# A DLRM tower on one core: half the gathered groups turned through VectorE and HBM, marks shared with ScalarE, lookups in another place

## The chip, the core and the metric

The kernel runs on one core of a Trainium2 chip. The metric is the device time of one execution in microseconds (us), as the median of a few runs. The program is one launch, with no arithmetic on the host beyond laying out inputs. Engines are called TensorE (PE in the profile; PEld is its weight load), VectorE (DVE), ScalarE (ACT), GpSimd (POOL) and SyncE (SP, which issues most DMAs).

## What is computed

For 2048 samples there are 128 dense features and 26 ids. Each id picks a row of 128 numbers from its own table. The 27 vectors of a sample (the dense one and 26 rows) are multiplied with each other, the 351 products of different vectors follow the dense features, and three layers come after.

```python
e = jnp.stack([tbl_0[ids[:, 0]], ..., tbl_25[ids[:, 25]]], axis=1)
combined = jnp.concatenate([dense[:, None, :], e], axis=1)          # (2048, 27, 128)
interactions = jnp.einsum('bfd,bgd->bfg', combined, combined)
z = jnp.concatenate([dense, interactions[:, TRIU_I, TRIU_J]], axis=1)   # 128 + 351
h = jnp.concatenate([z, dense], axis=1)                             # 607
h = jnp.maximum(h @ W_top1 + b_top1, 0.0)                           # 512
h = jnp.maximum(h @ W_top2 + b_top2, 0.0)                           # 256
y = h @ W_top3                                                      # 1
```

Ten of the tables have 1000 or 1250 rows, the others 12500 or 125000.

## The kernel before, in words

The samples come in 16 tiles of 128, two tiles to a pair, eight pairs. Products of the 27 vectors are taken by TensorE, which needs each vector with its 128 numbers on the partitions: `feats[d, u, sample, feature]`, where u is the even or the odd tile of a pair.

**Gathered features.** Sixteen features of large tables are gathered by GpSimd: one indirect DMA per feature and tile brings 128 rows of 512 bytes into `emb` (line 357), with samples on the partitions. `emb` has three slots, so a gather for tile t waits until tile t - 3 has left its slot (line 352). A gather also waits for a place in TensorE's planned order: `places_of` lists the places of a pair with lengths, and `pace` lets a gather go at most `PACE_LEAD` = 0.7 of a pair ahead of its due place (line 354). TensorE turns the gathered rows: `flip(t, k)` makes four transposes against the identity for group k of four features (line 375) into one of three PSUM banks, and ScalarE copies the bank into `feats` (`keep`, line 567).

**Looked-up features.** The ten small tables lie in SBUF, each split into two parts (`hi`, `lo`). VectorE compares the ids of a pair with row numbers and writes a matrix of ones and zeros, called marks (line 603); TensorE multiplies tables and marks (`look_up`, line 395), which gives the rows already turned, and ScalarE copies them (`keep_looked`, line 650). A table is handled in two halves, so a pair has halves 0 to 19, of 4 chunks (halves 0 to 13) or 5 (14 to 19): 86 marks and 172 matmuls a pair, in five lookup groups of two tables. The buffer of marks holds 28 chunks, seven halves, so VectorE can be at most that far ahead. In pair 0 ScalarE makes the marks of tables 3 and 6: Square of (row number - id), then Relu(1 - square) (lines 718 and 724).

**Products and layers.** `gram(t, part)` takes the products of a tile in four pieces (line 417); it needs all copies into `feats` of its tile. VectorE then lays the products out (`lay_out`: two transposes at line 581, a copy at line 589), TensorE turns them (`pair_rows`, line 428), ScalarE copies them (line 670), and the layers of a pair run in the next pair, in steps between the pieces of gram (lines 446 to 466).

**Order.** Each engine's order is written out by hand, with semaphores between. TensorE does for a pair: lookup groups 0 to 4 (flips of the even tile between groups 2 and 3 in pairs 0 to 2), then `even_gram` (gram of the even tile, layer pieces and the four flips of the odd tile), then `odd_gram` (gram of the odd tile, layer pieces and, from pair 2 on, the four flips of the next even tile). ScalarE and VectorE follow the same order in line. The three PSUM banks are handed round: `turns` lists flips and lookup groups in TensorE's order, and each waits until the bank's user three turns ago has been copied out (`emptied_by`). SyncE loads ids for a pair (line 278) once the marks of the pair before are made, stores results, and loads dense columns (line 287).

## Time and profile before

| | us |
|---|---|
| median of 3 runs (lowest, highest) | 380.72 (379.66, 381.41) |
| the profiled execution, its own time | 382.16 |
| its span, first to last instruction | 379.7 |
| TensorE, VectorE, GpSimd, ScalarE busy in it | 351.1, 257.0, 245.7, 135.6 |
| mean granted TensorE clock, share of full speed | 0.996 |

The profile is one execution with every instruction's start and end. Busy time is the time in which an engine ran an instruction; matmuls overlap in the pipeline. The chain of waits is followed back from the last instruction: at each step to what released it, or to the instruction ahead of it on its engine. A window's row gives the busy time of each engine in that stretch, with its instructions in brackets. "Landing" is the time from a DMA's issue to its semaphore.

### The profile page before, as it was taken

What the parts mean: (1) busy time and instruction counts of PE and PEld (TensorE: products, weight loads), DVE (VectorE), ACT (ScalarE), POOL (GpSimd) and SP (SyncE); (2) the same over time, 40 slices, a digit from 0 to 9 for tenths busy, and PEclk for the clock granted to TensorE, in tenths of its full rate; (3) what the DMA queues carried; (4) which work ended last, traced back from release to release, by engine and by line L of the source; (5) the groups of instructions that cost most, each with busy time, mean ns of one, the idle gap of its engine ahead of it and who ended that gap; (6) DMA issues with size and microseconds to landing.
All of it is one profiled execution on the core that took longest, in us unless ns stands there. A gap on an engine that the chain in (4) does not pass through costs nothing.

```text
span 379.7 us, 14259 instructions
## 1 busy us (share of the span) xinstructions
PE 351.1 (92%) x6336; PEld 316.5 (83%) x6336; DVE 257.0 (68%) x732; ACT 135.6 (36%) x222; POOL 245.7 (65%) x260
## 2 busy tenths in 40 slices
PE   0786988999999997999999999999999999999996
PEld 0675877988799885998899887998889988998886
DVE  2999898914998086980899439990799619991220
ACT  2897222334133342213432244213433243322332
POOL 5777777777777777777777676676677666730000
PEclk9999999999999998999999999999999999999999
DMA  7974522142222322223222311223122312210000
GB/s 230 413 272 126 197 54 60 50 126 55 57 54 72 107 52 63 78 59 119 52 53 56 113 51 52 77 51 119 52 53 51 118 51 53 52 35 3 3 2 2
DMA packets 14014, 31.73 MB, mean 84 GB/s; under 512 B 5389, under 2 KB 6413, under 8 KB 13954
## 3 DMA queue, kind: packets, MB, share of 16 engines
q0 software_dynamic: 8192, 16.79, 16.5%
q1 hardware_dynamic: 5762, 14.04, 10.4%
q8 instruction: 50, 0.82, 0.9%
q14 instruction: 10, 0.08, 0.1%
HBM read 30.81 MB, written 0.01 MB: 81 GB/s over the span
## 4 chain that ended last, share of the span: by engine, by line
PE 73%; DVE 13%; ACT 5%; issue 3%; DMA 3%; POOL 1%; SPq 1%; DVEq 0%
PE flip_ps L395 30%; PE gram_ps L417 12%; DVE marks L603 11%; PE mlp_ps L446 11%; PE flip_ps L375 8%; PE mlp_ps L455 7%; PE mlp_ps L448 4%; DMA feats<-small_rows 2%; ACT marks L718 2%; ACT hi L730 2%; PE pairs_ps L428 1%; POOL emb L357 1%; DMA emb<-tbl,idx 1%; ACT feats L650 1%; DVE dots L581 1%
## 5 line engine op out<-in xcount | busy, mean ns | idle before, releaser
L357 POOL DMA_INDIRECT emb<-tbl,idx x256 | 245.5, 959 | 91.2 <-issue 55.8
L603 DVE TENSOR_SCALAR marks<-id_cols,row_no 125x256 fp32r<-125x256 int16 x672 | 207.0, 385 | 4.4 <-PE flip_ps L395 4.4
L395 PE MATMUL flip_ps<-marks,hi 125*128 125x256 f32 x688 | 169.3, 288 | 14.0 <-DVE marks L603 13.9
L395 PE MATMUL flip_ps<-marks,lo 125*128 125x256 f32 x688 | 165.9, 283 | 0.2 <-issue 0.2
L395 PEld LDWEIGHTS flip_ps<-marks,hi 125*128 125x128 f32 x688 | 131.3, 191 | 17.9 <-issue 15.1
L395 PEld LDWEIGHTS flip_ps<-marks,lo 125*128 125x128 f32 x688 | 131.5, 191 | 0.0
L581 DVE STREAM_TRANSPOSE dots<-gram_ps 128x864 f32<-128x864 f32 (+1 forms) x32 | 25.3, 827 | 97.1 <-PE gram_ps L417 97.1
L650 ACT COPY feats<-flip_ps 128x512 f32<-128x512 f32 x40 | 33.1, 827 | 120.4 <-PE flip_ps L395 117.5
L417 PEld LDWEIGHTS gram_ps<-feats 128*27 128x27 f32 x4096 | 44.5, 104 | 23.3 <-issue 20.4
L567 ACT COPY feats<-flip_ps 128x512 f32<-128x512 f32 x64 | 44.8, 722 | 45.9 <-PE flip_ps L375 45.9
L417 PE MATMUL gram_ps<-feats 128*27 128x27 f32 x4096 | 53.6, 192 | 5.1 <-issue 4.0
L446 PE MATMUL mlp_ps<-xT,w1p_sb 117*128 117x256 f32 (+1 forms) x216 | 47.7, 357 | 0.4 <-ACT y_sb L686 0.4
L375 PE MATMUL flip_ps<-ident,emb 128*128 128x128 f32 x256 | 41.1, 286 | 6.0 <-DMA emb<-tbl,idx 2.6
L678 ACT ACTIVATE hT<-mlp_ps,b_sb 128x256 f32<-128x256 f32 (+1 forms) x54 | 24.3, 451 | 55.5 <-PE mlp_ps L448 35.1
L446 PEld LDWEIGHTS mlp_ps<-xT,w1p_sb 117*128 117x128 f32 x216 | 35.7, 190 | 3.6 <-issue 0.6
L375 PEld LDWEIGHTS flip_ps<-ident,emb 128*128 128x128 f32 x256 | 27.3, 141 | 9.1 <-ACT feats L650 3.1
L455 PE MATMUL mlp_ps<-hT,w_sb 128*128 128x256 f32 (+1 forms) x144 | 31.0, 358 | 0.1
L455 PEld LDWEIGHTS mlp_ps<-hT,w_sb 128*128 128x128 f32 x144 | 24.6, 190 | 2.9 <-issue 0.3
L448 PE MATMUL mlp_ps<-dense_sb,w1d_sb 128*128 128x256 f32 (+1 forms) x72 | 19.8, 356 | 0.0
L448 PEld LDWEIGHTS mlp_ps<-dense_sb,w1d_sb 128*128 128x128 f32 x72 | 13.1, 191 | 1.4
L589 DVE COPY pair_dots<-dots 128x351 f32<-128x351 f32 x16 | 12.4, 778 | 0.5
L670 ACT COPY xT<-pairs_ps 117x384 f32<-117x384 f32 x16 | 8.0, 499 | 8.0 <-PE pairs_ps L428 8.0
(25 smaller groups left out, 67.3 us busy)
## 6 DMA issues: line engine op xcount, KB each, us to landing
emb<-tbl,idx POOLq DMA_INDIRECT x256
id_cols<-ids_in_pairs SPq DMA_DIRECT2D x6, 640.0 KB
feats<-small_rows SPq DMA_DIRECT2D x5, 512.0 KB, 7.5
id_cols<-ids_in_pairs SPq DMA_DIRECT2D x4, 256.0 KB, 6.0
dense_sb<-dense_columns SPq DMA_DIRECT2D x4, 256.0 KB, 9.2
w1p_sb<-w_pairs SPq DMA_DIRECT2D x1, 702.0 KB
hT<-small_rows SPq DMA_DIRECT2D x1, 640.0 KB, 12.4
w1p_sb<-small_rows SPq DMA_DIRECT2D x1, 640.0 KB, 14.7
```

Source lines behind the costliest of these rows:

```text
L357: nc.gpsimd.indirect_dma_start(emb[:, v, (f - 1) * P:f * P], None, tables[order[f - 1]][:, :], bass.IndirectOffsetOnAxis(ap=idx[:, t, orde ...
L375: last = nc.tensor.transpose(flip_ps[:, m % FLIP_BANKS, (f - 1) % GROUP, :], emb[:, v, (f - 1) * P:f * P], ident[:, :])
L395: last = nc.tensor.matmul(flip_ps[:, m % FLIP_BANKS, 2 * (s % 2):2 * (s % 2) + 2, :], part[s][0:R[s], half * x + c, :], marks[0:R[s], MARK ...
L417: last = nc.tensor.matmul(gram_ps[QUAD * j:QUAD * j + F, n, 0:F], row, row, start=True, stop=True)
L446: nc.tensor.matmul(bank, w1p_sb[0:CHUNK, c, q * P:(q + 1) * P], xT[0:CHUNK, c, tiles_of, :], start=(c == 0), stop=False)
L448: last = nc.tensor.matmul(bank, w1d_sb[:, q * P:(q + 1) * P], dense_sb[:, i % DENSE_PAIRS, of], start=False, stop=True)
L455: last = nc.tensor.matmul(bank, w2_sb[:, c, (q - H1C) * P:(q - H1C + 1) * P], h1T[:, c, of], start=(c == 0), stop=(c == H1C - 1))
L567: copy(feats[:, u, :, 1 + GROUP * k:1 + GROUP * k + n], flip_ps[:, m % FLIP_BANKS, 0:n, :].rearrange("d f p -> d p f")).then_inc(s_kept[u], 1)
L581: nc.vector.transpose(dots[:, g0 * QUAD:(g0 + n) * QUAD].rearrange("p (g f) -> p g f", f=QUAD), gram_ps[:, :, 0:n].rearrange("p n g -> p g ...
L603: last = nc.vector.tensor_scalar(marks[0:R[s], MARKS_AT[h] + c, :], id_cols[0:R[s], s, :], row_no[0:R[s], s, half * x + c:half * x + c + 1 ...
L650: nc.scalar.copy(feats[:, :, :, f:f + n], flip_ps[:, m % FLIP_BANKS, 0:2 * n, :].rearrange("d (f u) p -> d u p f", u=2)).then_inc(s_found, 1)
L678: nc.scalar.activation(h[:, c, of], mlp_ps[:, q % 2, of], ACT.Relu, bias=b[:, c:c + 1]).then_inc(s_act, 1)
```

## The change

From tile 4 on, groups 0 and 1 of each tile go another way. VectorE transposes the group in blocks of 32 x 32 into a staging buffer (`block`), SyncE writes it to HBM (`spill`) and reads it back with four DMAs, each of which puts one block row in its place (`land`), and ScalarE copies it into `feats` from there instead of from PSUM. Groups 2 and 3 are still flipped on TensorE; those of an even tile move into the lookups of their own pair.

From pair 1 on ScalarE makes the marks of halves 11, 14 and 18; in pair 0 it makes 6, 7, 12, 13 and 18. Lookup group 0 of a pair moves into the odd gram of the pair before. In pair 0 the flips and lookups alternate in a given order, VectorE makes marks ahead of the splits, and the row numbers are loaded ahead of the first table. Ids for the next pair are loaded inside the loop of the pair before. The lead of gathers becomes 0.9, and the scratch for their descriptors is set to 4096.

```diff
-LOOK_FIRST = 3
-EARLY = 3
-PACE_LEAD = 0.7
-MARKED_BY_ACT = (3, 6)
+PACE_LEAD = 0.9
+FIRST_BY_HBM = 4
+BY_HBM = 2
+STAGED = 2
+LANDED = 2 * BY_HBM
+MARKED_BY_ACT = (6, 7, 12, 13, 18)
+LATER_BY_ACT = (11, 14, 18)
+FIRST_ORDER = ("L0", "L1", "F0", "L2", "F1", "F2", "L3", "F3", "L4")
...
+        def by_hbm(t, k):
+            return t >= FIRST_BY_HBM and k < BY_HBM
...
         @block.sync
+            def spill(t, k):
+                m = through(t, k)
+                sp.wait_ge(s_blocked, m + 1)
+                sp.dma_start(spilled[m, :, :, :], staged[:, m % STAGED, :, :, :].rearrange("p b s f -> p b (s f)")
+                             ).then_inc(s_spilled[m % STAGED], 16)
+            def land(t, k):
+                m = through(t, k)
+                if m >= LANDED:
+                    sp.wait_ge(s_kept[t % 2], kept(t - 2, k))
+                sp.wait_ge(s_spilled[m % STAGED], 16 * (m // STAGED + 1))
+                for b in range(QUADS):
+                    sp.dma_start(
+                        landed[QUAD * b:QUAD * (b + 1), m % LANDED, :, :].rearrange(
+                            "d (a s) f -> d a (s f)", a=QUADS),
+                        spilled[m, :, b, :].rearrange("(a d) r -> d a r", a=QUADS)).then_inc(s_landed[m % LANDED], 16)
...
-            load_table(0)
             sp.dma_start(row_no[:, :, :], row_numbers).then_inc(s_rows, 16)
+            load_table(0)
...
             for i in range(1, pairs):
-                if i >= 2:
-                    load_columns(i, slice(0, LOOKED_UP))
...
+                if i >= 2:
+                    move(2 * i, 1)
+                    move(2 * i + 1, 0)
+                    spill(2 * i + 1, 1)
+                if i + 1 < pairs:
+                    load_columns(i + 1, slice(0, LOOKED_UP))
+                if i >= 2:
+                    land(2 * i + 1, 1)
+                if i + 1 < pairs:
+                    move(2 * i + 2, 0)
...
         @block.gpsimd
-                        pool.wait_ge(s_flip, GROUPS * (t - SLOTS) + k + 1)
+                        if by_hbm(t - SLOTS, k):
+                            pool.wait_ge(s_blocked, through(t - SLOTS, k) + 1)
+                        else:
+                            pool.wait_ge(s_flip, flipped(t - SLOTS, k))
...
         @block.tensor
             def even_gram(i):
+                if i >= 2:
+                    layer(i - 1, 0)
+                    gram(2 * i, 0)
+                    layer(i - 1, 1)
+                    gram(2 * i, 1)
+                    layer(i - 1, 2)
+                    gram(2 * i, 2)
+                    flip(odd, 2)
+                    gram(2 * i, 3)
+                    flip(odd, 3)
+                    layer(i - 1, 3)
+                    return
...
             def odd_gram(i):
                 layer(i - 1, H1C)
                 gram(2 * i + 1, 0)
-                next_flip(0)
                 pair_rows(2 * i)
                 gram(2 * i + 1, 1)
-                next_flip(1)
+                look_up(i + 1, 0, (0,))
+                gram(2 * i + 1, 2)
                 layer(i - 1, H1C + 1)
-                gram(2 * i + 1, 2)
-                next_flip(2)
                 gram(2 * i + 1, 3)
-                next_flip(3)
                 third_layer(i - 1)
+                look_up(i + 1, 0, (1,))
...
+                look_up(i, 1)
...
+                    pair_rows(2 * i - 1)
+                    flip(2 * i, 2)
+                    look_up(i, 2)
+                    flip(2 * i, 3)
+                    look_up(i, 3)
+                    look_up(i, 4)
...
         def keep_flipped(engine, copy, t, k):
+            if by_hbm(t, k):
+                m = through(t, k)
+                engine.wait_ge(s_gram, PIECES * (t - 1))
+                engine.wait_ge(s_landed[m % LANDED], 16 * QUADS * (m // LANDED + 1))
+                copy(into, landed[:, m % LANDED, :, :]).then_inc(s_kept[u], 1)
+                return
...
         @block.vector
+            def block(t, k):
+                m, e = through(t, k), t % SLOTS
+                dve.wait_ge(s_emb[e][k], 16 * GROUP * (t // SLOTS + 1))
+                if m >= STAGED:
+                    dve.wait_ge(s_spilled[m % STAGED], 16 * (m // STAGED))
+                nc.vector.transpose(
+                    staged[:, m % STAGED, :, :, :].rearrange("p b s f -> p f b s"),
+                    emb[:, e, GROUP * P * k:GROUP * P * (k + 1)].rearrange("p (f b d) -> p f b d", f=GROUP, b=QUADS)
+                    ).then_inc(s_blocked, 1)
...
                 for h in range(AHEAD, HALVES):
-                    mark(i, h)
+                    if h not in LATER_BY_ACT:
+                        mark(i, h)
...
+                    if i >= 2 and h == 10:
+                        block(2 * i, 1)
+                    if i >= 2 and h == 17:
+                        block(2 * i + 1, 0)
+                if i >= 2:
+                    block(2 * i + 1, 1)
                 lay_out(2 * i)
                 if i + 1 < pairs:
                     for h in range(AHEAD):
                         mark(i + 1, h)
+                    block(2 * i + 2, 0)
...
         @block.scalar
+                act.wait_ge(s_gram, PIECES * 2 * i)
+                keep_looked(i, 0)
+                keep_dense(i)
+                mark_by_act(i, 11)
+                keep_looked(i, 1)
...
+                    keep_pairs(2 * i - 1)
+                    keep(2 * i, 0)
+                    keep(2 * i, 2)
+                    mark_by_act(i, 14)
+                    keep_looked(i, 2)
+                    keep(2 * i, 3)
+                    mark_by_act(i, 18)
+                    keep_looked(i, 3)
+                    keep(2 * i, 1)
+                    keep_looked(i, 4)
+                    activate(i - 1, range(0, 2))
+                    keep(2 * i + 1, 0)
+                    activate(i - 1, range(2, 3))
+                    keep(2 * i + 1, 2)
+                    keep(2 * i + 1, 3)
+                    activate(i - 1, range(3, 4))
+                    keep(2 * i + 1, 1)
+                    activate(i - 1, range(H1C, H1C + 1))
...
-    nc = bacc.Bacc("TRN2", target_bir_lowering=False, num_devices=1)
+    nc = bacc.Bacc("TRN2", target_bir_lowering=False, num_devices=1, dynamic_dma_scratch_size=4096)
```

## Rows read from the trace of the kernel before

**Rows 1.** The page's busy time: engine, us, share of the span, instructions

```profile
PE 351.1 (92%) x6336; PEld 316.5 (83%) x6336; DVE 257.0 (68%) x732; ACT 135.6 (36%) x222; POOL 245.7 (65%) x260
```

**Rows 2.** Windows, pairs 4 to 6: length, busy us by engine (instructions), clock, DMA

```profile
192.80:236.50 43.70, 43.44 (x788) 38.95 (x786) 31.02 (x93) 14.07 (x23) 30.44 (x32) 1.00 0.23 66
236.50:279.80 43.30, 42.92 (x787) 38.93 (x786) 30.56 (x93) 14.07 (x23) 30.40 (x32) 1.00 0.25 72
279.80:323.60 43.80, 43.44 (x793) 39.04 (x795) 31.13 (x93) 14.04 (x23) 30.29 (x32) 1.00 0.24 66
```

**Rows 3.** The chain of waits: start us, length us, work that ended last

```profile
101.36 7.79 PE flip_ps L395 x64
...
144.56 3.04 DMA emb<-tbl,idx
...
195.16 14.27 DVE marks L603 x47
...
217.51 0.58 PE flip_ps L375 x4
...
237.47 7.63 PE flip_ps L395 x63
245.43 12.67 PE flip_ps L395 x108
...
354.29 0.59 PE flip_ps L375 x4
```

**Rows 4.** TensorE's waits by line: us in total, times, longest

```profile
PE flip_ps L375 <- DMA emb<-tbl,idx: 2.6, 1, 2.6
```

**Rows 5.** One window behind that wait, columns as in group 2

```profile
147.70:152.00 4.30, 4.27 (x36) 3.75 (x37) 0.88 (x4) 0.79 (x2) 3.14 (x4) 0.60 0.32 65
```

**Rows 6.** GpSimd's timeline in pair 2, and all its gathers by tile

```profile
139.55 0.95 POOL L357 DMA_INDIRECT emb<-tbl,idx  x1 [0.30 <-PE gram_ps L417]
140.80 0.95 POOL L357 DMA_INDIRECT emb<-tbl,idx  x1 [0.30 <-issue]
...
L357 POOL DMA_INDIRECT emb<-tbl,idx x256: 939/947/1956, 2.8 to 336.2; - x128
```

**Rows 7.** ScalarE's timeline at the start: four squares, one pass over them

```profile
13.84 1.70 ACT L718 ACTIVATE marks<-id_cols,row_no 125x256 fp32r<-125x256 int16 x4
15.57 1.06 ACT L724 ACTIVATE marks<-marks 125x1024 fp32r<-125x1024 f32 x1
```

**Rows 8.** ScalarE's groups by line and form: count, busy us, mean ns, idle before

```profile
L567 ACT COPY feats<-flip_ps 128x512 f32<-128x512 f32 x64 | 44.8, 722 | 45.9 <-PE flip_ps L375 45.9
L650 ACT COPY feats<-flip_ps 128x512 f32<-128x512 f32 x40 | 33.1, 827 | 120.4 <-PE flip_ps L395 117.5 <-PE gram_ps L417 2.9
...
L670 ACT COPY xT<-pairs_ps 117x384 f32<-117x384 f32 x16 | 8.0, 499 | 8.0 <-PE pairs_ps L428 8.0
...
L661 ACT COPY feats<-dense_sb 128x256 f32<-128x256 f32 x8 | 5.6, 706 | 0.0
```

**Rows 9.** VectorE's groups by line and form, columns as in group 8

```profile
L581 DVE STREAM_TRANSPOSE dots<-gram_ps 128x864 f32<-128x864 f32 x16 | 17.3, 1081 | 97.1 <-PE gram_ps L417 97.1
...
L581 DVE STREAM_TRANSPOSE dots<-gram_ps 128x416 f32<-128x416 f32 x16 | 9.2, 573 | 0.0
```

**Rows 10.** SyncE's timeline at the start: two DMA issues in a row

```profile
0.75 0.39 SPq L300 DMA_DIRECT2D idx<-ids_by_sample  x1
1.20 0.41 SPq L278 DMA_DIRECT2D id_cols<-ids_in_pairs  x1
```

**Rows 11.** SyncE's line 287, the loads of dense columns, four of 256 KB

```profile
L287 SPq DMA_DIRECT2D dense_sb<-dense_columns x4: 440/456/718, 9.2 to 238.1; - x4
...
DMA to landing us min/median/max: 3.2/9.2/15.0
```

**Rows 12.** VectorE's timeline, start: first split, last marks of pair 0

```profile
8.29 1.23 DVE L611 TENSOR_TENSOR lo<-feats,hi 125x1024 fp32r<-125x1024 f32 x1 [6.34 <-ACT hi L730]
...
39.40 3.04 DVE L603 TENSOR_SCALAR marks<-id_cols,row_no 125x256 fp32r<-125x256 int16 x10
```

More of the change, by code:

```diff
@@ L537, in _ @@
                     continue
+                look_up(i, 1)
+                if i == 1:
+                    flip(2, 0)
+                    flip(2, 1)
+                    look_up(1, 2)
+                    pair_rows(1)
+                    flip(2, 2)
+                    look_up(1, 3)
+                    flip(2, 3)
+                    look_up(1, 4)
+                else:
+                    pair_rows(2 * i - 1)
[4 more added lines that the diff above has]
+                    look_up(i, 4)
                 if i == 1:
@@ L614, in _ @@
             nc.vector.memset(gram_ps[:, :, :], 0.0).then_inc(s_zeroed, 1)
-            for s in range(LOOKED_UP):
-                split_lo(s)
-                if s == 0:
-                    dve.wait_ge(s_rows, 16)
-                for h in (2 * s, 2 * s + 1):
-                    if h not in BY_ACT:
-                        mark(0, h)
+            dve.wait_ge(s_rows, 16)
+            for s in range(LOOKED_UP - 1):
+                for h in (2 * s, 2 * s + 1):
+                    if h not in MARKED_BY_ACT:
+                        mark(0, h)
+                split_lo(s)
+            split_lo(LOOKED_UP - 1)
+            mark(0, HALVES - 1)
             dve.wait_ge(s_w1_parts, 16 * 2)
@@ new lines, in _ @@
+                if s == 8:
+                    keep(0, 1)
+            keep_dense(0)
+            keep(0, 2)
+            mark_by_act(0, 18)
+            keep_looked(0, 3)
+            keep(0, 3)
+            keep_looked(0, 4)
+            keep_all(1)
+            for i in range(1, pairs):
+                if i == 1:
+                    keep_pairs(0)
+                act.wait_ge(s_gram, PIECES * 2 * i)
[3 more added lines that the diff above has]
+                keep_looked(i, 1)
+                if i == 1:
+                    keep(2, 0)
+                    keep(2, 1)
+                    mark_by_act(1, 14)
+                    keep_looked(1, 2)
+                    keep_pairs(1)
+                    keep(2, 2)
+                    mark_by_act(1, 18)
+                    keep_looked(1, 3)
+                    keep(2, 3)
+                    keep_looked(1, 4)
+                    act.wait_ge(s_weights, 16 * 5)
+                    activate(0, range(0, 1))
+                    keep_all(3, range(0, 1))
+                    activate(0, range(1, 2))
+                    keep_all(3, range(1, 3))
+                    activate(0, range(2, 3))
+                    keep_all(3, range(3, 4))
+                    activate(0, range(3, H1C + 1))
+                else:
+                    keep_pairs(2 * i - 1)
[16 more added lines that the diff above has]
+                    activate(i - 1, range(H1C, H1C + 1))
```

180 lines of the change are left out of this document (87 added, 93 removed).

## The prediction, made before the change was run

> **What bounds the kernel now.** I read the busy table first: TensorE 92% of the span, VectorE 68%, GpSimd 65%, ScalarE 36% [rows 1]. TensorE is the suspect, but a mean over stages says little, so I cut the span at the pairs of tiles. In the steady pairs 4 to 6 one pair takes 43.3 to 43.8 us, of which TensorE is busy all but 0.3 us, while ScalarE works 14 us and VectorE 31 [rows 2]. The chain of waits then shows who really ends each stretch [rows 3]: nearly everywhere TensorE's own order, but in pair 4 (and again in pair 6) the lookups hang on VectorE's marks. There the marks run without a gap and TensorE follows behind them; in pair 5 TensorE's lookups are the chain. So TensorE's own work sets about 43.3 us a pair, and the marks add up to half a microsecond in every second one.
>
> Two things lie outside this pattern. TensorE's largest single wait after the start is 2.65 us for a gather ahead of tile 6's last flip [rows 4], and the 4.3 us after it run at a mean granted clock of 0.60, that is, mostly at 1.2 instead of 2.4 GHz [rows 5]. GpSimd is why: up to then it issues a gather every 1.25 us without a pause [rows 6], so 32 gathers, one pair, cost it 40.06 us whatever else happens. This is the floor under any pair.
>
> **The change, part by part.** Let P be the moment in a pair when its first lookup group is done; the new order puts that group into the odd gram of the pair before.
>
> *Flips.* From tile 4 on, two groups of four a tile leave TensorE: 24 groups of four transposes at 0.585 us (the x4 rows of the chain) [rows 3], and TensorE is the chain there: 24 x 0.585 = **14.0 us**. Moving lookup group 0 and the other flips changes the order, not the number.
>
> *The gather wait.* Tile 6's last flip moves from the odd gram of pair 2 into the lookups of pair 3, about 12 us later in TensorE's order. Its gather's place in GpSimd's line is the same. So the wait goes, and with it the slow clock: 2.65 + 4.3 x 0.40 = **4.35 us** [rows 4, 5]. What is late next? The block transpose of (odd tile, group 1), which needs its gather 16 us after P. In pair 2 (its first lookup group is done near 105 us now [rows 3], near 104 with the start's gain below) that gather lands near 2.8 + 88 x 1.252 + 1.8 = 115 us [rows 6] and is needed near 104 + 16 = 120: 5 us of slack, and more in each later pair, since the pair I expect is longer than 40.06 us. The slot waits that gathers now have on the block transposes lie a tile and a half back; the larger lead (0.9 for 0.7) lets GpSimd run ahead. Cost: nothing, covered by that slack.
>
> *Marks moved to ScalarE.* VectorE loses 14 of its 86 marks a pair, 14 x 0.304 = 4.25 us (14.27 for 47) [rows 3], and the half microsecond by which marks held up pairs 4 and 6 goes: 2 x 0.45 = **0.9 us** [rows 2]. ScalarE gains three halves of 4, 5 and 5: squares at 0.425 us and a pass of 1.06 us over four (about 1.3 over five) [rows 7], so 2.75 + 3.45 + 3.45 = 9.65 us. ScalarE's 14 us become 24 of 41, but it is in order, and here the copies that free PSUM banks queue behind the marks.
>
> *Block transposes.* Four a pair. The same operation takes 1.08 us for 864 and 0.57 for 416 columns, so 512 would be 0.68; but its output goes out in single words 16 bytes apart, and where ScalarE writes single words 256 elements take as long (0.71 us) as 512 in fours (0.72) [rows 8, 9]. That excess over half a copy in fours, 0.35 us for 256, put on twice makes 1.37. I take 1.15 us, nearer this upper end, since the write pattern decides and half a copy understates a short one's fixed part. The Trainium skill (SBUF — State Buffer, section Door 1: The DMA port swizzle) speaks for the upper end: it says SBUF is accessed in 16-byte lines and each access that crosses to a new line pays. By the lower end the predicted time would be about 2 us shorter; no run here shows the operation. VectorE's timetable with it: layout of the odd tile until P + 0.3; halves 7 to 10, block, 12, 13, 15 to 17, block, 19 by P + 16. TensorE (a lookup matmul each 0.117 us, 12.67 for 108 [rows 3]) wants 12 at P + 9.2 and 19 at P + 17.0. So VectorE is covered by about 1 us. What the blocks add to its queue as waits, for the gather and for the spill that used their staging buffer two blocks ago, is met 3 us or more ahead.
>
> *The trip through HBM.* Per pair SyncE issues four spills of 256 KB and sixteen landings of 64 KB, 0.45 us apart [rows 10]: 9 us of its time, with the next pair's id columns queued behind the third spill (issued near P + 20, needed at P + 30). No row shows such a trip. Nearest below: an uncrowded 256 KB load takes 3.2 us from issue to landing [rows 11]. So: spill 3.2, four issues 1.8, then the last landing 2.4 (3.2 less its issue and some of the bytes), and 0.2 taken for two hand-overs: **7.6 us**. Nearest above: the median of those loads, 9.2 us, in the crowded start. I take the lower, since outside the start the DMA engines are a quarter busy. The Trainium skill's fit (DMA: Bandwidth & Descriptors, section Anatomy of one DMA) of about 2.0 us plus bytes / 436 GB/s would make it 6.3 us as an estimate, and the predicted time 3 us shorter.
>
> Who waits? Group 0 of the next even tile is tightest. Its block transpose stands behind the 28 marks that VectorE may run ahead, ends near P - 1.3, so it lands near P + 6.4. ScalarE's order is: lookup copy 0 and dense copy (to P + 1.3), marks 11 (4.1), lookup copy 1 (5.1), pairs copy (5.5), then the wait for this landing (6.4), two copies at 0.7 [rows 8] (7.8), marks 14 (11.25). TensorE wants marks 14 at P + 11.0. Then lookup copy 2 and a copy (12.6), marks 18 (16.1), wanted at 15.8. So **ScalarE is late by some 0.3 to 0.6 us a pair; I take 0.5**, 6 x 0.5 + 0.25 in pair 1 = 3.25 us lost. The other three landings have 1 to 5 us of cover.
>
> *The start.* Marks ahead of the splits, and half 18 on ScalarE, bring VectorE's last mark some 3 us earlier (0.8 from not waiting for the first table [rows 12], 1.5 from half 18, the rest from order). But ScalarE now ends last: casts, early copies, marks 12 and 13, then 18 near 40.3, so the lookups end near 42.7 where VectorE's last mark of 42.4 [rows 12] let them end at 43.8: **1.1 us**, between 0 and 3. The smaller scratch for gathers' descriptors: nothing if three gathers in flight fit; else GpSimd waits for each landing (rival below).
>
> **Sum.** 14.0 + 4.35 + 0.9 + 1.1 - 3.25 = 17.1 us off a span of 379.7: 362.6. That makes a steady pair 40.9 + 0.5 = 41.4 us, still over the 40.06 of GpSimd. The profiled execution took 382.16, 2.46 more than its span; less 17.1 it is 365.1. The median of the runs shown is 1.44 below the profiled one, so **364 us**.
>
> **Rivals.** *The trip is long and the pair hangs on it (slower).* Every microsecond over 7.6 stops ScalarE at that copy and, through marks 14, TensorE in each of six pairs. All gains (20.35 - 0.25) are spent when the pair loses 3.35 us, at a trip of about 10.5. At 9.2 for the spill alone, a trip of 13.6, a pair loses 6.5 us: 380.7 - 20.1 + 39 = 400 us, before the clock falls as it did after 2.65 us of idling [rows 5]. For: the spill writes HBM, sixteen small landings follow. Against: uncrowded loads land in 3.2. The Trainium skill (same page and section) warns that a completion can take surprisingly long when the write goes to HBM; the only such writes here are the results, 1 KB each. Chance 0.14.
>
> *A middling trip, or ScalarE's marks and copies slower together.* Trip of 9 to 10 us: a pair loses 2 to 2.8, the time is 373 to 378. Chance 0.16.
>
> *GpSimd becomes the bound.* If the first pairs gain more than I think, flips and blocks catch up with the gathers, and each pair is 40.06 plus what the waits add. The last gather would land near 2.8 + 256 x 1.252 + 2 = 325 us [rows 6], and what follows the flip that uses it took 25.4 us (from 354.29) [rows 3], so the end could come at 351 at the earliest: this caps the gain and is no loss, 357 to 360 us. Chance 0.10. If instead the smaller scratch serialises gathers at 3.04 us each, the last one's issue to landing [rows 3], 32 of them are 97 us a pair and the time over 750. GpSimd's steady cadence [rows 6] leaves room for it only if the old room was barely enough. Chance 0.02.
>
> **Numbers.** Forecast case 0.58 (359 to 371), the rivals as given. Faster by over 0.5% (about what a measurement can tell from no change): forecast, capped and most of the middling case, 0.58 + 0.10 + 0.11 = 0.79. Within: the rest of the middling case and the mildest of the long trips, 0.06. Slower: 0.15. Range: the low end is all gains with 3 us at the start and no late mark (22.25 off: 358.5), less 1.5 for a shorter block; the high end is the middling case: 357 to 378.
>
> **What would show it.** Right: 160 transposes on TensorE for 256; a pair near 41.4 us; no wait for a gather, no slow clock near 150 us; TensorE's waits in the lookups on ScalarE's marks, short; VectorE about 31 us a pair (4.25 less, 4.6 more); block transposes near 1.15 us, trips near 7.6. Wrong: a pair over 43 us; TensorE's clock falling in each pair; ScalarE idle for microseconds ahead of the copies from the landed groups; gathers spaced wider than 1.25 us at the start.

## The result, and the profile after

The changed kernel takes **369.6 us** (median of 4 runs, 368.5 to 371.2) where the kernel before took 381.1 beside it: ratio 0.9706, interval 0.9676 to 0.9735. The forecast was 364.0 in a range of 357 to 378: the right direction, two thirds of the gain. The profiled execution has a span of 366.0 us (forecast 362.6) and took 368.48. Three executions further down (two of ten in experiment 4, one of four of the kernel shifted by 64) were in a slower state, over 1.5% above the fastest of their kernel, and stand in no median or ratio.

In the changed kernel line 478 is the lookup, 458 the flip, 500 the gram, 529 to 548 the layers, 705 the block transpose, 669 the copy of a landed group. First the windows, pairs 2 to 6, which answer to [rows 2]: length, busy us of TensorE, its weight loads, VectorE, ScalarE and GpSimd (instructions in brackets), granted clock, DMA.

```profile
104.05:145.85 41.80, 40.79 (x772) 36.98 (x771) 30.61 (x83) 22.38 (x40) 31.61 (x34) 1.00 0.43 121
145.85:188.25 42.40, 40.70 (x772) 36.82 (x771) 30.38 (x83) 22.46 (x40) 32.17 (x34) 1.00 0.45 127
188.25:230.95 42.70, 40.70 (x772) 37.05 (x771) 30.87 (x83) 22.43 (x40) 32.33 (x35) 1.00 0.42 119
230.95:273.35 42.40, 41.20 (x773) 37.32 (x772) 30.76 (x83) 22.39 (x40) 32.04 (x35) 1.00 0.45 126
273.35:314.40 41.05, 40.86 (x772) 36.91 (x771) 30.29 (x83) 22.55 (x40) 30.99 (x34) 1.00 0.43 122
```

TensorE works 40.7 to 41.2 us in every pair, but only pair 6 is as short as its work. In pairs 2 to 5 TensorE stands for 1.0 to 2.0 us, at full clock. What it waits for is in its waits by line (us in total, times, longest), the rows over 1 us:

```profile
PE flip_ps L478 <- DVE lo L730: 11.2, 3, 9.1
PE gram_ps L500 <- issue: 8.3, 9, 1.3
PE flip_ps L458 <- DMA emb<-tbl,idx: 2.2, 1, 2.2
PE flip_ps L478 <- ACT marks L842: 2.0, 2, 1.5
PE flip_ps L478 <- ACT feats L779: 1.4, 2, 1.1
```

All but the second row lie in pair 0, up to 0.3 us of the last one at the start of pair 1. "issue" is time in which the engine waited for nothing that the profile shows; that row was 4.0 us in the kernel before, 0.6 of it from pair 1 to pair 6. One such gap in the chain of waits of pair 2 (start, length, what):

```profile
135.76 0.52 PE pairs_ps L511 x3
136.27 0.65 PE gram_ps L500 x48
136.93 1.00 issue
137.93 0.26 PE gram_ps L500 x9
```

It falls in the middle of a gram piece, between two matmuls that wait for nothing. **What is late is TensorE's program.** The page's DMA queues (packets, MB, share) have one for instructions:

```profile
q8 instruction: 49, 0.80, 1.0%
```

That is 16 KB a packet, for 12,633 records of TensorE (6240 matmuls, as many weight loads, the rest its sequencer's), 258 a packet. Counting TensorE's records in order (weight loads, matmuls and its sequencer's), each of the unexplained gaps stands at the same place in a block of 256: at 193 modulo 256. Of the 36 such places from pair 1 to pair 6 seven have a gap of 0.4 to 1.2 us, 5.8 us together; in the kernel before it is one of 37, 0.36 us. The Trainium skill (Runtime: NRT & Kernel Launch, section Instruction fetch mechanics) says that an engine's instructions are refilled in blocks of 16 KiB, 256 instructions, and that crossing a boundary is mostly hidden. The trace agrees on the size of the block; hidden it is at 29 of the 36, and at the others it costs up to 1.2 us.

The block transposes and the path through HBM, from the lines' own views:

```profile
L705 DVE STREAM_TRANSPOSE staged<-emb x24: 1084/1108/1151, 100.3 to 329.7; 128x512 f32<-128x512 f32 x24
```

```profile
L669 ACT COPY feats<-landed x24: 729/750/794, 109.3 to 343.8; 128x512 f32<-128x512 f32 x24
...
  DMA landed<-spilled: 0.3, 1
```

A block transpose took 1.11 us, and of 24 landed groups ScalarE waited for one, 0.3 us. SyncE's timeline shows two trips, of the first only the landing: four issues of landings, a spill, four landings.

```profile
188.20 1.73 SPq L354 DMA_DIRECT2D landed<-spilled  x4
...
194.81 0.34 SPq L342 DMA_DIRECT2D spilled<-staged  x1
196.95 1.76 SPq L354 DMA_DIRECT2D landed<-spilled  x4
```

From the spill's issue to the first landing's is 2.14 us here (the spill itself: 2.3 us median, 2.0 to 4.5), and the four issues are 1.76.

At the start the lookups end at 40.7 us where they ended at 43.8, but pair 1 begins at 60.7 against 61.05. The chain of waits, then windows behind it (columns as above):

```profile
46.02 3.16 DMA emb<-tbl,idx
49.17 0.14 issue
49.31 0.63 PE flip_ps L458 x4
```

```profile
47.10:49.30 2.20, 0.00 (x0) 0.02 (x1) 2.20 (x6) 0.07 (x1) 1.73 (x2) 1.00 0.27 60
49.30:51.00 1.70, 1.69 (x14) 1.70 (x15) 1.67 (x5) 0.74 (x1) 1.10 (x2) 0.92 0.22 51
51.00:53.00 2.00, 2.00 (x46) 1.77 (x49) 2.00 (x8) 0.00 (x0) 1.69 (x2) 0.50 0.28 66
53.00:55.00 2.00, 2.00 (x55) 1.94 (x46) 1.14 (x4) 0.00 (x0) 1.39 (x3) 0.71 0.14 33
```

TensorE, 3 us early, waits 2.2 us for the last gather of tile 1, and then has a mean granted clock of 0.92, 0.50 (that is 1.2 of 2.4 GHz) and 0.71, which costs another 0.14 + 1.0 + 0.58 = 1.7 us. It is the pattern of [rows 4, 5], 98 us earlier. The gather itself is later, too: it began at 46.0 us, where tile 1's last gather began at 44.35 in the kernel before. The slow clock is not in every execution: two of the four kept a mean granted clock of 1.00, with spans of 366.8 and 367.6 us.

### The profile page after: what moved, and what is told of

Read it like the earlier page. It is cut to its first block, busy times and chain, and to the rows that moved or that the text cites. A ratio compares the mean times of both kernels' runs of the same rounds, so it can differ in the third digit from the quotient of the medians.

```text
span 366.0 us, 14312 instructions
## 1 busy us (share of the span) xinstructions
PE 336.4 (92%) x6240; PEld 305.5 (83%) x6240; DVE 249.0 (68%) x653; ACT 198.2 (54%) x347; POOL 247.1 (68%) x260
## 4 chain that ended last, share of the span: by engine, by line
PE 82%; POOL 9%; issue 5%; ACT 1%; DMA 1%
PE flip_ps L478 39%; PE gram_ps L500 12%; PE mlp_ps L529 12%; POOL emb L440 9%; PE mlp_ps L538 8%; PE flip_ps L458 4%; PE mlp_ps L531 4%; PE pairs_ps L511 2%; DMA emb<-tbl,idx 1%; PE mlp_ps L548 1%; DMA idx<-ids_by_sample 0%; ACT marks L835 0%; ACT marks L842 0%; ACT feats L779 0%; ACT hT L807 0%
## 5 line engine op out<-in xcount | busy, mean ns | idle before, releaser
L722 DVE TENSOR_SCALAR marks<-id_cols,row_no 125x256 fp32r<-125x256 int16 x569 | 176.1, 384 | 9.6 <-PE flip_ps L478 6.5
L500 PE MATMUL gram_ps<-feats 128*27 128x27 f32 x4096 | 52.2, 193 | 8.7 <-issue 8.3
L835 ACT ACTIVATE marks<-id_cols,row_no 125x256 fp32r<-125x256 int16 x119 | 50.3, 505 | 0.8 <-PE flip_ps L478 0.8
L529 PE MATMUL mlp_ps<-xT,w1p_sb 117*128 117x256 f32 (+1 forms) x216 | 49.1, 363 | 1.0 <-issue 0.6
L779 ACT COPY feats<-flip_ps 128x512 f32<-128x512 f32 x40 | 32.8, 821 | 28.7 <-PE flip_ps L478 25.8
L673 ACT COPY feats<-flip_ps 128x512 f32<-128x512 f32 x40 | 29.1, 730 | 20.0 <-PE flip_ps L458 18.4
L842 ACT ACTIVATE marks<-marks 125x1280 fp32r<-125x1280 f32 (+1 forms) x26 | 30.8, 1185 | 0.8
L458 PE MATMUL flip_ps<-ident,emb 128*128 128x128 f32 x160 | 24.9, 280 | 2.2 <-DMA emb<-tbl,idx 2.2
L705 DVE STREAM_TRANSPOSE staged<-emb 128x512 f32<-128x512 f32 x24 | 26.7, 1112 | 0.0
L458 PEld LDWEIGHTS flip_ps<-ident,emb 128*128 128x128 f32 x160 | 17.6, 140 | 3.2 <-issue 2.3
```

The source lines that it names most:

```text
L458: last = nc.tensor.transpose(flip_ps[:, m % FLIP_BANKS, (f - 1) % GROUP, :], emb[:, v, (f - 1) * P:f * P], ident[:, :])
L500: last = nc.tensor.matmul(gram_ps[QUAD * j:QUAD * j + F, n, 0:F], row, row, start=True, stop=True)
L529: nc.tensor.matmul(bank, w1p_sb[0:CHUNK, c, q * P:(q + 1) * P], xT[0:CHUNK, c, tiles_of, :], start=(c == 0), stop=False)
L673: copy(into, flip_ps[:, turn_flip(t, k) % FLIP_BANKS, :, :].rearrange("d f p -> d p f")).then_inc(s_kept[u], 1)
L722: last = nc.vector.tensor_scalar(marks[0:R[s], MARKS_AT[h] + c, :], id_cols[0:R[s], s, :], row_no[0:R[s], s, half * x + c:half * x + c + 1 ...
L779: nc.scalar.copy(feats[:, :, :, f:f + n], flip_ps[:, m % FLIP_BANKS, 0:2 * n, :].rearrange("d (f u) p -> d u p f", u=2)).then_inc(s_found, 1)
```

## Experiments

Times are medians, ratios are to the kernel before on the same chip. "Gaps" are the unexplained gaps at 193 modulo 256, over 0.3 us each, between 61 and 313 us of the profiled execution (about 36 block edges). Each is of one execution, and executions of one kernel differ by 1 to 6 us in span.

**1. No trip through HBM.** ScalarE copies the group out of a tile that VectorE's block transposes fill directly; the spills and landings are gone, the order of TensorE stays. What it leaves out is the placing of the block rows, so its results are not the tower's.

```diff
-                    staged[:, m % STAGED, :, :, :].rearrange("p b s f -> p f b s"),
+                    landed[:, m % LANDED, :, :].rearrange("p (b s) f -> p f b s", b=QUADS),
...
-                    move(2 * i, 1)
-                    move(2 * i + 1, 0)
-                    spill(2 * i + 1, 1)
```

> The changed kernel without the trip through HBM: VectorE writes its block transposes straight into the landing buffer, SyncE issues none of the 24 spills and 96 landings, and every engine keeps its order. The four block rows of a group are then not put in their places, so groups 0 and 1 of tiles 4 to 15 are left untransposed across blocks. Theory A (the order): TensorE's unexplained idle time in the pieces of gram (8.9 us by the profile after the change, 4.0 before) comes from gram pieces that follow each other too closely for the blocks in which its instructions are brought; it stays, 7 to 9 us, and the time is within 1.5 us of the changed kernel's (a ratio to the kernel before of 0.967 to 0.975). Theory B (the traffic): the 12 MB of spills and landings delay those instruction blocks; the idle time falls to 3 to 4 us and the time by 4 to 6 us (ratio 0.955 to 0.961).

363.0 us, ratio 0.955 (0.949 to 0.961). Gaps fall from 5.8 to 3.6 us, in four places; with those of pair 0 the row is

```profile
PE gram_ps L465 <- issue: 6.3, 7, 1.2
```

So the transfers have a part in the gaps, and the larger part stays without them. The wait for gathers at the start is split in two there, and the clock stays at 1.00.

**2. Spread.** Only TensorE's order is altered: more long work stands between the even tile's last two gram pieces, between the odd tile's first two, and a lookup instead of a layer between its last two (the last argument of `look_up` is the half of a table).

```diff
                     gram(2 * i, 2)
                     flip(odd, 2)
-                    gram(2 * i, 3)
                     flip(odd, 3)
+                    gram(2 * i, 3)
...
                 gram(2 * i + 1, 0)
+                layer(i - 1, H1C + 1)
                 pair_rows(2 * i)
...
                 gram(2 * i + 1, 2)
-                layer(i - 1, H1C + 1)
+                look_up(i + 1, 0, (1,), (0,))
                 gram(2 * i + 1, 3)
                 third_layer(i - 1)
-                look_up(i + 1, 0, (1,))
+                look_up(i + 1, 0, (1,), (1,))
```

> The changed kernel with TensorE's order alone altered from pair 2 on, so that no two gram pieces of the odd tile stand next to each other: layer step 5 between pieces 0 and 1, half a lookup between pieces 2 and 3, and both flips of the odd tile between pieces 2 and 3 of the even one. Same work, same traffic. Theory A: the unexplained idle time falls by 4 us or more; the time falls by 2 to 5 us (ratio 0.957 to 0.966), unless the later layout of the odd tile (by about 1 us) makes VectorE's marks late, which would show as TensorE waiting for marks. Theory B: the idle time stays within 1.5 us of 8.9 and the time within 1.5 us.

367.0 us, 0.965 (0.960 to 0.971). No gap is left from pair 1 to pair 6, with all the transfers in place; the row by issue that remains lies in pair 0.

```profile
PE gram_ps L500 <- issue: 2.6, 3, 1.1
```

Part of what the gaps had cost went into another wait, seen in the chain of waits:

```profile
125.33 5.22 DMA emb<-tbl,idx
130.56 0.14 issue
130.69 0.63 PE flip_ps L458 x4
```

TensorE, sooner at tile 5's last flip, now stands 1.8 us for its gather, which took 5.22 us from issue. Another gather was waited for at 87 us (0.5). The wait at the start is still there too: 3.6 us in all for gathers.

**3. Marks back on VectorE.** The three halves that ScalarE took in every later pair are marked by VectorE again.

```diff
-LATER_BY_ACT = (11, 14, 18)
+LATER_BY_ACT = ()
...
-                mark_by_act(i, 11)
```

> The changed kernel with the marks of halves 11, 14 and 18 back on VectorE from pair 1 on. VectorE then makes 58 instead of 44 marks between the layout and the last half, 17.7 us instead of 13.4, plus two block transposes of 1.11. If VectorE had 1 us of cover, as the prediction said, each of pairs 2 to 7 gets longer by 2.5 to 3.5 us and the time by 15 to 21 us (ratio 1.01 to 1.03). If the shared marks were of no use, because TensorE is the bound either way, the time stays within 2 us (ratio 0.966 to 0.976).

386.6 us, 1.020 (1.013 to 1.028): 17 us over the changed kernel and slower than the one before. TensorE's waits show a row that is not there with the marks shared.

```profile
PE flip_ps L478 <- DVE marks L722: 7.8, 14, 0.9
```

The row holds 7.8 of the 16.1 us by which the span is longer than the changed kernel's; what makes up the rest is not shown. VectorE's marks are now late in the lookups: with four block transposes a pair it needs the room that the shared marks give it. The forecast priced the sharing at 0.9 us, from the marks that were late in the kernel before; here it carries the rest of the change.

**4. The traffic alone.** The kernel before, with the same spills and landings of data that nothing reads, the smaller scratch for descriptors, and the id loads at their new place in SyncE's order.

```diff
+                    move(m + 1, i, 10)
+                    move(m + 2, i, 17)
+                    spill(m + 3, i, 19)
...
-    nc = bacc.Bacc("TRN2", target_bir_lowering=False, num_devices=1)
+    nc = bacc.Bacc("TRN2", target_bir_lowering=False, num_devices=1, dynamic_dma_scratch_size=4096)
```

> The kernel before with the changed kernel's DMA traffic beside it and no use made of it: from pair 2 on four writes of 256 KB to HBM a pair and sixteen reads of 64 KB back, issued at the same places of SyncE's order, from a weight tile into a buffer that nobody reads; also the small scratch for the gathers' descriptors. Theory B: unexplained idle time of TensorE from pair 2 on rises from 0.6 us to 4 us or more, and the time by 3 to 6 us (ratio 1.008 to 1.016). Theory A: it rises by less than 1.5 us and the ratio is 0.996 to 1.004. A scratch that is too small for the gathers in flight would show as gathers spaced wider than 1.25 us.

382.0 us, 1.004 (1.001 to 1.008). In the profiled execution, the longest of the eight counted (385.2 us, the next 383.4), gaps rise from 0.4 to 5.4 us in the old order, the longest 2.9, and with them TensorE's row of waits by issue, 4.0 us before:

```profile
PE gram_ps L452 <- issue: 9.6, 10, 2.9
```

So the transfers alone make gaps, and cost this kernel 0.4%. That is less than the gaps, for a loss of the kernel before is gone here: its 2.65 us wait for a gather has no row, and pair 3 takes 43.7 us where it took 47.3, from the end of one odd tile's gram to the next. Three gathers in 256 took 5.0 us on GpSimd; the others kept their 0.94, so the smaller scratch doesn't serialise them.

**5. The start.** Pair 1's first lookups go around tile 1's last flip.

```diff
-                    look_up(1, 0, (0,))
-                    gram(1, 0)
-                    look_up(1, 0, (1,))
+                    gram(0, 3)
+                    look_up(1, 0, (0,))
+                    flip(1, 3)
+                    look_up(1, 0, (1,))
+                    gram(1, 0)
```

> Pair 1's first lookup group is moved from behind flip(1, 3) to the two sides of it (feature 0 ahead of the flip, feature 1 behind it); nothing else is altered. Theory A, that the changed start lost its gain because TensorE stood 2.2 us in front of the fourth gather group of tile 1 and its clock then fell: the wait at 47.1 us shrinks to under 1 us, no slice after it is below 0.95, pair 1 begins by 58.5 us instead of 60.7, and the run is 2 to 4 us shorter than the changed kernel (365.6 to 367.6 us, ratio to the kernel before 0.959 to 0.965). Theory B, that the gathers themselves set the start: TensorE meets the same line of gathers again in pair 1 or 2, the wait turns up there at 1.5 us or more, and the run stays within 1 us of the changed kernel (ratio 0.968 to 0.973).

368.7 us, 0.966 (0.960 to 0.971). At the start theory A holds: no wait for a gather, no slow clock until 131 us, and pair 0's last gram ends at 58.5 us instead of 60.1. But the whole run gains little, and the gaps sum to 7.7 us. In pair 2 TensorE meets no gather, but its program; from the chain of waits:

```profile
127.62 0.43 PE mlp_ps L531 x2
128.05 0.28 PE gram_ps L500 x21
128.33 2.70 issue
131.04 0.56 PE gram_ps L500 x40
```

The instruction packet began only at 128.6. This is where the id columns of the next pair land (640 KB, 7.6 us from issue) with a spill and landings around them; the 16 DMA engines were 0.95 and 0.89 busy from 124 to 128. The granted clock was 0.70 in the 4 us behind. So in this execution the microseconds came back in pair 2, by another way than theory B said. It is the longest of the four, 370.7 us; the others, 367.8 to 368.8, kept a mean granted clock of 1.00, and where they lost time is not shown.

**6. Spread, with that start**, and in pair 2 alone flip(5, 3) behind the fourth gram piece.

> The spread order of TensorE, the start of y_start, and in pair 2 alone flip(5, 3) behind the fourth piece of the gram as in the changed kernel. Theory A: the instruction gaps of pairs 2 to 6 are gone as in x_spread (0 to 0.5 us in place of 5.8), the start gives another 2 us, and the run takes 363 to 366 us, ratio 0.953 to 0.961. Theory B, the gathers are next in line: each microsecond taken out ahead of pair 3 comes back as a wait for a gather, waits on gathers sum to 3 us or more, and the run stands where x_spread stood, 366.5 to 368 us, ratio 0.963 to 0.968.

**365.3 us**, 0.958 (0.952 to 0.964): theory A, and faster than both kernels. Windows of pairs 2, 4 and 6, then TensorE's waits:

```profile
100.65:141.96 41.31, 41.25 (x771) 37.32 (x763) 30.64 (x82) 22.33 (x40) 31.25 (x34) 1.00 0.43 118
...
184.33:225.70 41.37, 41.28 (x775) 37.37 (x766) 30.60 (x82) 22.19 (x40) 31.31 (x34) 1.00 0.43 122
...
267.04:308.33 41.29, 41.23 (x774) 37.50 (x772) 30.58 (x82) 22.38 (x40) 31.23 (x34) 1.00 0.43 122
```

```profile
PE gram_ps L500 <- issue: 3.2, 3, 1.4
...
PE flip_ps L458 <- DMA emb<-tbl,idx: 0.4, 1, 0.4
```

TensorE is busy all but 0.1 us of these pairs, the 3.2 us of issue lie in pair 0, and the span is 361.6. Yet pairs 2 to 6 together take 207.7 us, only 2.7 less than in the changed kernel: with pair 3, of 42.4 us, TensorE's work in them is 207.2 us for 204.2, so half of what the gaps had cost is spent on longer work. Why the work is longer in this order is not shown.

**7. Flips back on TensorE.** No block transposes and no transfers; marks, lookups and start of the changed kernel.

```diff
-FIRST_BY_HBM = 4
+FIRST_BY_HBM = 16
...
+                flip(2 * i, 0)
+                flip(2 * i, 1)
                 look_up(i, 2)
                 pair_rows(2 * i - 1)
                 flip(2 * i, 2)
```

> The path through HBM is taken out of the changed kernel: every group is flipped on TensorE again, the four flips of an odd tile between the pieces of the even gram and those of an even tile between the lookups; the lookups inside the odd gram, the marks on ScalarE and the start stay. Theory A, that the flips were worth what the sum said (14.0 us) and that the instruction gaps took back about 6: the gaps of pairs 2 to 6 fall from 5.8 to under 1.5 us and the run takes 376 to 379 us, 7 to 10 us over the changed kernel, ratio to the kernel before 0.987 to 0.995. Theory B, that the flips were worth less than the sum said, since they filled waits of TensorE: the run takes 371 to 374 us, ratio 0.974 to 0.982, with gaps as in the changed kernel. Theory C, that the lookups and the marks alone gain little or nothing: 380 us or more.

376.0 us, 0.986 (0.979 to 0.993), at the lower edge of theory A: the span is 372.4, one gap of 0.9 us. So lookups, marks and start alone take 379.7 - 372.4 = 7.3 us off by the profiled executions and 5.8 by the medians, where the forecast's terms for them (the gather wait, the marks, the start) sum to 6.35; the flips with their path give 6.4 more as the change has them, and 10.8 with the order and the start of experiment 6. The 6.4 have parts: up to the end of pair 1's gram this kernel is 2.1 us ahead of the changed one, and from there on it takes 8.5 us more, 13.5 with each kernel's gaps (0.9 and 5.8) taken out.

**8. Splits of one input.** VectorE's splits of the tables, which subtract one tile from another, become a scaling of one tile, so the second part of each table is no longer the remainder.

```diff
-                nc.vector.tensor_tensor(lo[s][0:R[s], :, :], waiting(s)[0:R[s], :, :], hi[s][0:R[s], :, :].bitcast(fp32),
-                                        ALU.subtract).then_inc(s_lo, 1)
+                nc.vector.tensor_scalar(lo[s][0:R[s], :, :], waiting(s)[0:R[s], :, :], row_no[0:R[s], s, 0:1], None,
+                                        ALU.mult).then_inc(s_lo, 1)
```

> The ten splits of VectorE read one input instead of two (the second part of each table is then the table scaled by a row number, not the remainder; that part of the computation is altered). Theory A, that a two-input operation of VectorE holds up the gather that GpSimd is writing at that moment: none of the first 32 gathers takes over 1.2 us on GpSimd (five took 1.56 to 1.97 us in the changed kernel, the others 0.94), tile 1's last gather starts 3 to 5 us sooner than at 46.0 us, and TensorE's 2.2 us wait for it goes. Theory B, that those gathers were long for another reason (addresses, the queue): four or more of the first 32 still take over 1.5 us, and the last one starts within 1 us of 46.0.

Between the two theories (367.5 us in its one run). All gathers of the changed kernel, then of this one (ns, least/median/most; first and last start):

```profile
L440 POOL DMA_INDIRECT emb<-tbl,idx x256: 940/944/1971, 2.8 to 326.5; - x128
```

```profile
L440 POOL DMA_INDIRECT emb<-tbl,idx x256: 940/944/1462, 2.8 to 324.2; - x128
```

Four of the first 32 still took 1.24 to 1.46 us instead of five of 1.56 to 1.97. Each of these nine lies across a split, while VectorE's marks, which run through most of the same stretch, lengthened none. The split itself became shorter: its rows, first changed kernel, then this one.

```profile
L730 DVE TENSOR_TENSOR lo<-feats,hi x5: 1211/1269/1272, 7.8 to 19.9; 125x1024 fp32r<-125x1024 f32 x5
```

```profile
L730 DVE TENSOR_SCALAR lo<-feats,row_no x5: 741/754/942, 8.2 to 19.9; 125x1024 fp32r<-125x1024 f32 x5
```

The last gather of tile 1 started at 43.7 us instead of 46.0, and TensorE's wait for it is gone. So the split is what holds the gathers up, but not by its second input alone. The times show it closely. In the changed kernel each gather that began during a split, at least 0.06 us from either end of it, ended 0.81 to 0.83 us behind the split, six of six; those that began with a split or ahead of it took 0.94 to 0.95. Behind the one-input split the same 0.81 to 0.82 holds, five of five; and there three gathers that began 0.25 to 0.36 us ahead of a split were held up as well, and ended 0.12 us behind it. The Trainium skill (SBUF — State Buffer, section Who interferes with whom) says that a VectorE instruction with two inputs in SBUF contends with a GpSimd instruction that reads SBUF, and that a one-input one contends too when it runs in a two-port mode. The first agrees with the 1.56 to 1.97 us; the pace of the second form (1024 elements in 0.75 us) and its long gathers go with the second, but no run here shows the mode itself.

**9 to 12. The block's edge moved.** 32 or 64 small matmuls (64 or 128 instructions) stand ahead of the first flip, in the changed kernel and in that of experiment 6; each later instruction moves by so many places in its block.

```diff
+                for n in range(32 if (t, k) == (0, 0) else 0):
+                    nc.tensor.matmul(flip_ps[0:F, m % FLIP_BANKS, 0, 0:F], ident[:, 0:F], ident[:, 0:F],
+                                     start=True, stop=True)
```

> The changed kernel with 32 small matmuls (27 columns, 64 instructions of TensorE with their weight loads) ahead of the first flip, into a bank that the flip then fills; every later instruction stands 64 places further in its block of 256, and nothing else is altered. At most 3 us of work at the start. Theory P (the place of a block's edge decides): the gaps of pairs 2 to 6 lie again at one place modulo 256, 64 instructions earlier in the program than before, on other stretches of work, and their sum moves by 2 us or more from 5.8. Theory O (the order decides: dense stretches of gram pieces outrun the supply wherever the edges fall): the sum stays between 4 and 8 us.

> As z_after64 with 64 small matmuls (128 instructions, half a block), at most 6 us of work at the start. Theory P: the sum of the gaps in pairs 2 to 6 differs from 5.8 us by 2 us or more, and from that of z_after64. Theory O: 4 to 8 us again.

> The spread order with the start and pair 2 of y_best, shifted by 64 instructions as z_after64. Theory O: still under 1.5 us of gaps in pairs 2 to 6, time 363 to 368 us (y_best and at most 3 us for the small matmuls). Theory P: y_best stood well by luck, and the gaps come back with 3 us or more in this kernel or in z_best128.

> y_best shifted by 128 instructions. Theory O: under 1.5 us of gaps in pairs 2 to 6, time 363 to 371 us. Theory P: 3 us or more in this one or in z_best64.

```
kernel                     gaps, us (number)   span    median   ratio (interval)
changed kernel             5.8  (7)            366.0   369.6    0.971 (0.968 to 0.974)
  shifted by 64            2.9  (3)            364.2   366.6    0.961 (0.953 to 0.968)
  shifted by 128           9.5  (10)           369.5   369.8    0.970 (0.963 to 0.976)
experiment 6               0    (0)            361.6   365.3    0.958 (0.952 to 0.964)
  shifted by 64            3.2  (2)            369.2   370.1    0.969 (0.962 to 0.976)
  shifted by 128           0    (0)            362.0   365.7    0.961 (0.955 to 0.966)
```

Work added at the start makes the changed kernel no slower, at 64 its span is shorter, and the sums of 2.9 and 9.5 us lie outside the 4 to 8 of theory O; taken alone, it does not hold in these executions. At 64 the two orders have about the same gaps, and at 0 and 128 (a gram piece is 128 instructions) they lie far apart, so the order counts too. By time alone the shift is not clear of noise: the intervals of the changed kernel's three ratios meet. TensorE's issue row moves with them: the kernel shifted by 64, then by 128.

```profile
PE gram_ps L503 <- issue: 5.5, 7, 1.5
```

```profile
PE gram_ps L503 <- issue: 11.5, 12, 2.3
```

In the first, one pair that no gap falls into shows what the changed order costs by itself, 40.67 us:

```profile
142.07:182.74 40.67, 40.60 (x772) 36.83 (x758) 30.19 (x83) 22.47 (x40) 30.62 (x34) 1.00 0.45 129
```

Experiment 6 shifted by 64 lost 2.2 us to a gather at 87 us and 2.2 to a packet at 131, each with a slower clock behind it.

**What decides a gap.** For all 681 block edges of the fourteen profiled executions the table sets how long ahead of the edge the last instruction packet ended against whether a gap over 0.3 us follows (a packet that ended behind the edge can be the late one or one for a later block):

```
packet ended ahead of the edge by     with gap   without   mean gap
less than 0 (ended behind the edge)   20         148       1.64 us
0 to 0.6 us                           49          38       0.87 us
0.6 to 0.9 us                         16          23       0.47 us
0.9 to 1.3 us                          2          38       0.36 us
over 1.3 us                            0         347
```

A packet that ended over 1.3 us ahead never left a gap, 347 times of 347; most gaps follow one that ended just before. Two more counts leave little room for another cause. Of the fourteen executions' 86 pauses of TensorE over 0.3 us that no semaphore explains, from start to end, all 86 stand at 193 modulo 256, in the shifted kernels too. And in all 86 TensorE went on 1.20 to 1.64 us after the last instruction packet had ended, whether the gap was 0.3 or 2.9 us long. So three things enter: where the edge falls in the order (gram pieces, whose 48 matmuls and weight loads above took 0.65 us, or lookups, where 14 matmuls take 1.84), how dense the order is around it, and how late the transfers make the packet. Experiments 9 to 12, 2, and 1 and 4 move one each. How the gaps divide among them is not a sum, and each count is of one execution.

## Why the prediction was right and wrong

- **Flips, 14.0 us: right.** 96 transposes are gone (6240 matmuls for 6336), and where no gap falls a pair takes 40.7 to 41.05 us; the sum without ScalarE's lateness said 40.9. Experiment 7 gives 13.5 us from pair 2 on, gaps taken out.
- **Gather wait and slow clock, 4.35: right** for pairs 2 and 3: no wait, clock 1.00.
- **Marks, 0.9: right in sign**, no wait for marks after pair 0; that the sharing is needed shows in experiment 3, its size by itself in no run.
- **Block transpose, 1.15: measured 1.11.** The upper bound was the one to lean to. The Trainium skill's rule about 16-byte lines (SBUF — State Buffer, section Door 1: The DMA port swizzle), which spoke for that end, goes with it; no run here compares another layout.
- **The trip, 7.6: about right, and its consequence wrong.** One trip that ScalarE waited for ran from a block's end at 143.40 to the copy at 151.50 us, 8.1; the next, from 185.28, was over by 193.56. The Trainium skill's fit (DMA: Bandwidth & Descriptors, section Anatomy of one DMA), from which the prediction had 6.3 us as an estimate, is stated there for DMAs that GpSimd issues; these were SyncE's, and the 8.1 decides. But "ScalarE is late by some 0.3 to 0.6 us a pair", 3.25 us, did not occur. The step that failed is VectorE's timetable: the block was to end 1.3 us before P, and in the six pairs it ended 2.0 to 3.2 us before ScalarE's copy of that lookup group (185.28 and 188.52 in pair 4). VectorE had more room than I gave it, 30.4 us of work in 42.
- **The start, 1.1 forecast, 0.4 measured.** The lookups end 3.1 us sooner, the top of its range. But TensorE then stands for a gather, and the clock falls. The sentence that failed is "Cost: nothing, covered by that slack": slack for gathers was worked out for pair 2 and not for pair 0, where splits lengthen gathers by 0.6 to 1.0 us each, and by the change's own order of marks and splits in sum more than before.
- **What the sum lacked: the supply of TensorE's program**, 5.8 us from pair 2 to pair 6. The kernel before showed the same gaps, 4.0 us in the row of waits by issue, 3.4 of it in pair 0, where gram pieces stand close together; I moved flips from between such pieces and sent transfers through the same DMA engines without asking what that row was.

The span by these: 362.6 + 5.8 - 3.25 + 0.7 = 365.9, measured 366.0; the 5.8 hold 0.4 that the kernel before had as well, so the fit is closer than its terms are known. That the forecast came as near as it did is in part luck: a loss of 3.25 us that did not occur stood against 5.8 us that the sum lacked. The other 2.2 us of the 5.6 between forecast and median are not in the kernel's steps: the profiled execution before was above its median (by 1.44 against the runs first shown), the one after is 1.15 below.

Of the rivals none decided. The long and the middling trip are out (one wait of 0.3 us); GpSimd's bound shows only in waits of pairs 0 to 2 (experiments 2 and 6); the smaller scratch doesn't serialise (gathers every 1.25 us).

## What to carry to other kernels

When an engine that bounds the kernel has an idle row named "issue" in mid-work, count its instructions from one gap to the next: if they are whole blocks apart, as the multiples of 256 here, it is likely waiting for its program. Short instructions in a row, a busy DMA system, or an edge moved by edits elsewhere then change the time, here by up to 1.3%. Spread short instructions among long ones before moving work onto the DMA engines, and try a shift of the edge before you believe a difference of 1%. Where a step is made early, look at what it will now wait for in its own stretch, not in the stretch whose numbers are at hand.

## What was not expected of the hardware

- A block of 256 TensorE instructions not in place in time costs 0.3 to 2.9 us, with nothing in the profile but "issue"; TensorE goes on 1.20 to 1.64 us after the block's packet has ended.
- The granted clock fell (0.70 over 4 us) behind a 2.7 us gap for instructions, as it did behind waits for gathers of 2.2 and 2.65.
- A gather took 1.56 to 1.97 us instead of 0.94 where it lay across a two-input VectorE instruction of 1.2 to 1.5 us, and 1.24 to 1.46 across a faster one-input one. In both cases a gather that began within the split ended 0.81 to 0.83 us behind it.
